# Weight statistics and ternary weights of the last feed-forward layer, placed elsewhere; its closing output groups regrouped

## The diff under test

The sums of |w1| and |w2| move into stage 2: 128 loads of 256 KB, issued by GpSimd through two small buffers, each summed by VectorE, five to each half step of the blocks; the means are formed in the first tile of stage 3. The first eight weight pieces are loaded when stage 3's matmuls are through. w1's pieces are now ordered so that the first eight hold a quarter of the hidden channels; the first tile starts on one quarter, and the rest of w1 and w2 is made ternary beside it. "Below" is computed by ScalarE (a sign, then a rectifier) for two pieces of three and by GpSimd for the third. In a step of stage 4 the first four output groups stand among the last 20 hidden groups and four close the step; the next tile's maximum and scale are formed under these. Some buffers become smaller, single or separate.

```diff
+        def wsum_of(h, oc):
+            i = 5 * (h - 2) + {0: 0, 1: 1, 3: 2, 5: 3, 6: 4}.get(oc, 1000)
+            return i if h >= 2 and 0 <= i < 128 else None
+        def wsum_load(e, i):
+            if i >= 2:
+                e.wait_ge(S["p4ab"], i - 1)
...
+            e.dma_start(stg[i % 2][:], src).then_inc(S[f"wp{i % 2}"], 16)
+        def vector_wsum(e, h, oc):
...
+            e.tensor_reduce(parts[:, i:i + 1], stg[i % 2][:], AXX, ALU.add, apply_absolute_value=True).then_inc(S["p4ab"], 1)
...
         def p2_gpsimd(e):
             prep_lora_load(e, 1)
-            for u in range(DCH, 6 * DCH):
-                if u % DCH == 0 and u > DCH:
-                    prep_lora_load(e, u // DCH)
+            for u in range(DCH, 2 * DCH):
                 prep_mult(e, u)
-                if u == 43:
-                    p2_residual(e, 0)
-            e.wait_ge(S["dqa"], 6 * DCH)
...
+            wsum_load(e, 0)
+            wsum_load(e, 1)
+            for h in range(2 * NK):
+                gpsimd_wsum(e, h, (0, 1))
+                for u in units_of(h)[:1]:
...
+                    prep_mult(e, u)
+                gpsimd_wsum(e, h, (3, 5, 6))
+                for u in units_of(h)[1:]:
+                    prep_mult(e, u)
...
+                if h in (18, 20, 22, 24, 26):
+                    p2_residual(e, (h - 18) // 2)
...
             sync_x_spill(e, 3)
+            e.wait_ge(S["p3mm"], 40 * NT)
+            for i in range(8):
+                wq_load(e, i)
             sync_x_spill(e, 4)
...
-            for i in range(32):
-                scalar_wsum(e, i)
...
-                src = io["w1T"].rearrange("(c p) w -> p c w", p=128)[:, i // 4, (i % 4) * 1024:(i % 4 + 1) * 1024]
+                src = io["w1T"].rearrange("(c p) w -> p c w", p=128)[:, i % 8, (i // 8) * 1024:(i // 8 + 1) * 1024]
...
+        def scalar_wq_below(e, i):
+            if i % 3 == 2:
+                return
...
+            e.activation(wa[i % 3][:], st2[i % 8][:], AF.Sign, bias=wsc[:, k:k + 1], scale=-1.0).then_inc(S["p4wa"], 1)
...
+            e.activation(wa[i % 3][:], wa[i % 3][:], AF.Relu).then_inc(S["p4wa"], 1)
+        def gpsimd_wq(e):
...
+            for i in range(2, 64, 3):
...
+                e.tensor_scalar(wa[2][:], st2[i % 8][:], wsc[:, k:k + 1], None, ALU.is_lt,
...
-        H0 = 16
+        H0 = 12
...
-            n = 32 - H0
-            for oc in range(8):
-                out += [ys[oc]] + hs[H0 + n * oc // 8:H0 + n * (oc + 1) // 8]
-            return out
+            n = (32 - H0) // 4
+            for oc in range(4):
+                out += [ys[oc]] + hs[H0 + n * oc:H0 + n * (oc + 1)]
+            return out + ys[4:]
...
-        CPAT = {17: 0, 25: 1, 31: 2}
+        CPAT = {15: 0, 24: 1}
...
         def tensor_h(e, t, hc):
+            if t == 0 and hc % 8 == 0:
+                e.wait_ge(S["p4wq"], hc + 8)
...
         def p4_tensor(e):
-            e.wait_ge(S["p4wq"], 32)
...
                     if kind == "y":
                         tensor_y(e, s, i)
+                        if s + 1 < JB and i == 5:
+                            tensor_c_max(e, s + 1)
+                        if s + 1 < JB and i == 6:
+                            tensor_c_scale(e, s + 1)
...
         def p4_vector(e):
-            for i in range(0, 32, 2):
-                vector_wq_pair(e, i)
...
+            for i in range(8):
+                wq_final(e, i)
...
                     vector_conv(e, s + 1, i)
-                    if s == -1 and i % 2 == 1:
-                        vector_wq_pair(e, 32 + i - 1)
-                    if s >= 0 and i == 2:
-                        vector_c_scale(e, s)
+                    if s == -1:
+                        for p in range(8 + 7 * i // 4, 8 + 7 * (i + 1) // 4):
+                            wq_final(e, p)
                     if s >= 0:
                         for k in range(16):
-                            if min(5 + k, H0 - 1) == i:
+                            if min(k, H0 - 1) == i:
                                 vector_c_round(e, s, k)
...
+                    if i == 31:
+                        vector_conv_end(e, s + 1)
+                        vector_c_part(e, s + 1, 2)
+                        vector_c_part(e, s + 1, 3)
```

More of the change, by code:

```diff
@@ L249, in build_fused @@
             xn = sb(s2, "xn", [128, DCH * ST], BF16)
+            parts = sb(s2, "wparts", [128, 128], F32)
+            with scope() as s:
+                stg = [sb(s, f"wst{i}", [128, 512], F32) for i in range(2)]
             s1b = sb(s2, "s1b", [128, ST], F32)
@@ L270, in build_fused @@
             xq = [sb(s4, f"p4xq{i}", [128, DCH * TW], BF16) for i in range(2)]
-            rb1 = [sb(s4, f"p4rb{i}", [128, TW], F32) for i in range(2)]
+            rb1 = sb(s4, "p4rb", [128, TW], F32)
             hring = sb(s4, "p4h", [128, 5 * TW], BF16)
-            acc = sb(s4, "p4acc", [128, 6 * OW], F32)
+            acc = sb(s4, "p4acc", [128, 4 * OW], F32)
             with scope() as s:
-                wa = [sb(s, f"wa{i}", [128, 1024], BF16) for i in range(2)]
+                wa = [sb(s, f"wa{i}", [128, 1024], BF16) for i in range(3)]
             tmp = sb(s4, "p4tmp", [128, 4 * OW], F32)
+            ytmp = sb(s4, "p4yt", [128, 2 * OW], F32)
             s2b = sb(s4, "p4s2", [128, OW], F32)
@@ L729, in p2_sync, with gpsimd_wsum @@
                 p2_reload(e, t)
+        def wsum_of(h, oc):
[4 more added lines that the diff above has]
+                e.wait_ge(S["p4ab"], i - 1)
+            if i < 64:
+                src = io["w1T"].rearrange("(c p) w -> p c w", p=128)[:, i // 8, (i % 8) * 512:(i % 8 + 1) * 512]
+            else:
+                src = io["w2T"].rearrange("(c p) w -> p c w", p=128)[:, (i - 64) // 2, (i % 2) * 512:(i % 2 + 1) * 512]
+            e.dma_start(stg[i % 2][:], src).then_inc(S[f"wp{i % 2}"], 16)
+        def vector_wsum(e, h, oc):
+            i = wsum_of(h, oc)
+            if i is None:
+                return
+            e.wait_ge(S[f"wp{i % 2}"], 16 * (i // 2 + 1))
+            e.tensor_reduce(parts[:, i:i + 1], stg[i % 2][:], AXX, ALU.add, apply_absolute_value=True).then_inc(S["p4ab"], 1)
+        def gpsimd_wsum(e, h, ocs):
+            for oc in ocs:
+                i = wsum_of(h, oc)
+                if i is not None and i + 2 < 128:
+                    wsum_load(e, i + 2)
         def p2_reload(e, t):
@@ L754, in p2_gpsimd @@
             prep_lora_load(e, 1)
-            for u in range(DCH, 6 * DCH):
-                if u % DCH == 0 and u > DCH:
-                    prep_lora_load(e, u // DCH)
+            for u in range(DCH, 2 * DCH):
                 prep_mult(e, u)
-                if u == 43:
-                    p2_residual(e, 0)
-            e.wait_ge(S["dqa"], 6 * DCH)
[L762 to L765, removed]
+            wsum_load(e, 0)
[3 more added lines that the diff above has]
+                for u in units_of(h)[:1]:
+                    if u % DCH == 0:
+                        prep_lora_load(e, u // DCH)
+                    prep_mult(e, u)
+                gpsimd_wsum(e, h, (3, 5, 6))
+                for u in units_of(h)[1:]:
+                    prep_mult(e, u)
+                if h == 21:
+                    e.wait_ge(S["dqa"], 6 * DCH)
+                    e.dma_start(Wv[:].rearrange("p (c w) -> p c w", c=DCH),
+                                io["WvT"].rearrange("(c p) w -> p c w", p=128)).then_inc(S["p3wv"], 16)
+                if h in (18, 20, 22, 24, 26):
+                    p2_residual(e, (h - 18) // 2)
             wu = io["WuT"].rearrange("(c p) w -> p c w", p=128)
@@ L1155, in tensor_ln_var @@
                 e.wait_ge(S["x3e2"], nx)
+            if which == "2" and t == 1:
+                e.wait_ge(S["p4ws"], 2)
             for ch in range(DCH):
@@ L1224, in vector_xn, with tensor_wmean, vector_wtotal, vector_wmean @@
                             ALU.mult).then_inc(S["p3xn"], 1)
+        def tensor_wmean(e):
+            e.wait_ge(S["p4ws"], 1)
+            e.wait_ge(S["p3va"], 1)
+            e.matmul(ps_tx[:, 0:2], onesf[:], wsc[:, 0:2], start=True, stop=True).then_inc(S["p4wm"], 1)
+        def vector_wtotal(e):
+            e.wait_ge(S["p4ab"], 128)
+            e.tensor_reduce(wsc[:, 0:2], parts[:].rearrange("p (m i) -> p m i", m=2), AXX, ALU.add).then_inc(S["p4ws"], 1)
+        def vector_wmean(e):
+            e.wait_ge(S["p4wm"], 1)
+            e.tensor_scalar(wsc[:, 2:4], ps_tx[:, 0:2], 1.0 / 4096.0, 1e-5, ALU.mult, ALU.max).then_inc(S["p4ws"], 1)
+            e.wait_ge(S["p4ws"], 2)
+            e.tensor_scalar(wsc[:, 4:6], wsc[:, 2:4], 0.5, None, ALU.mult, ALU.bypass).then_inc(S["p4ws"], 1)
+            e.tensor_scalar(wsc[:, 6:8], wsc[:, 2:4], -0.5, None, ALU.mult, ALU.bypass).then_inc(S["p4ws"], 1)
+            e.tensor_scalar(wsc[:, 8:10], wsc[:, 2:4], 1.0 / 127.0, None, ALU.mult, ALU.bypass).then_inc(S["p4ws"], 1)
         def vector_x_max(e, t):
@@ L1376, in p3_tensor @@
                         tensor_ln_var(e, LNE["2", t + 1])
```

(153 more changed lines are left out.)

91 lines of the change are left out of this document (25 added, 66 removed), and 4 rows, old and new, of the table SEMS.

## The computation

```python
def act_quant(x):
    scale = 127.0 / jnp.clip(jnp.max(jnp.abs(x), axis=-1, keepdims=True), 1e-05)
    return jnp.clip(jnp.round(x * scale), -128, 127) / scale
def weight_quant(w):
    scale = 1.0 / jnp.clip(jnp.mean(jnp.abs(w)), 1e-05)
    return jnp.clip(jnp.round(w * scale), -1, 1) / scale
h = bit_linear(x, w1)                       # 1024 -> 4096, quantized x and w1
h = depthwise_conv1d(h, conv_w, conv_b)     # 3 taps
h = silu(h)
y = bit_linear(h, w2)                       # 4096 -> 1024
x = _layernorm(x + y)
```

## Where the time went without the edit

| what | us |
|---|---|
| median of 3 runs (lowest, highest) | 2509.65 (2493.52, 2512.21) |
| the profiled execution's own time, beside its span | 2478.47, 2476.9 |
| PE, VectorE, ScalarE, GpSimd busy in the span | 1596.9, 1436.2, 965.2, 681.0 |
| 720 to 1000 (280 us, end of stage 2, start of stage 3): PE, VectorE busy | 236.61, 151.19 |
| 1370 to 1400, 1400 to 1430, 1430 to 1490, 1490 to 1600: PE busy | 0.00, 5.16, 5.16, 0.56 |
| 1600 to 2000 (400 us): PE, VectorE, ScalarE, GpSimd busy | 254.62, 345.56, 122.52, 153.75 |
| 2000 to 2360 (360 us): the same | 260.62, 308.05, 131.87, 112.55 |
| one scaling of a hidden group on VectorE (L1787), one tap (L1796) | 0.481, 0.667 |

### One profiled run, no edit

How to read it: one execution, slowest core, us unless ns; L and a number is a source line. 1 busy time by engine, 2 the same in 40 slices (tenths; PEclk the granted TensorE clock), 3 DMA queues, 4 the chain that set the end, 5 groups by cost and what they waited for, 6 DMA issues and landing times.

```text
span 2476.9 us, 32970 instructions; the slowest of 8 cores (2456.3 to 2476.9 us)
## 1 busy us (share of the span) xinstructions
PE 1596.9 (64%) x10168; PEld 1018.2 (41%) x10168; DVE 1436.2 (58%) x2260; ACT 965.2 (39%) x1617; POOL 681.0 (27%) x549
## 2 busy tenths in 40 slices
PE   0655568588979799878786000053777678578575
PEld 0444423244434444434443000032556567466464
DVE  0222176355545655465662221689788888889882
ACT  0202136586856553453533233022233343343331
POOL 0143320123232400013112211664323323323324
PEclk9976568889998899989898555566789788788787
DMA  9398943444348360010112678653001010110011
GB/s 213 82 177 179 188 131 73 114 120 133 104 112 158 89 103 1 1 28 13 36 41 81 167 211 277 225 180 105 16 12 41 6 46 18 29 46 6 30 35 34
DMA packets 105004, 226.78 MB, mean 92 GB/s; under 512 B 8960, under 2 KB 56192, under 8 KB 98816
## 3 DMA queue, kind: packets, MB, share of 16 engines
q1 hardware_dynamic: 87664, 145.69, 20.7%
q0 software_dynamic: 10512, 45.42, 11.0%
q10 hardware_dynamic: 6656, 33.56, 4.4%
HBM read 239.52 MB, written 30.54 MB: 109 GB/s over the span
## 4 chain that ended last, share of the span: by engine, by line
PE 35%; DVE 18%; DMA 16%; issue 12%; ACT 8%; POOL 6%; SPq 1%; another core or an unknown queue 1%; DVEq 1%; ACTq 0%; POOLq 0%
PE p4pm L1693 8%; PE p4pm L1681 6%; DVE p4acc L1796 5%; DMA sbf<-sTe_i 4%; PE psm L1370 4%; PE psm L834 4%; PE psm L1365 3%; PE psm L812 3%; DMA xqd<-xqb 3%; DMA qb<-qTw_i 2%; POOL p4tmp L1998 2%; DMA wst<-w2T_i 2%; DVE p4c L1835 2%; DVE p4h L1787 2%; POOL wa L1576 2%
## 5 line engine op out<-in xcount | busy, mean ns | idle before, releaser
L1681 PE MATMUL p4pm<-p4xq,p4w1q 128*128 128x260 bf16 x2048 | 310.1, 315 | 141.8 <-DVE p4w1q L1584 94.2
L1901 ACT ACTIVATE p4acc<-p4h,cb,cw 128x256 f32<-128x256 bf16 x256 | 152.2, 599 | 557.1 <-DVE p4h L1787 557.1
L1796 DVE SCALAR_TENSOR_TENSOR p4acc<-p4h,cw,p4acc 128x256 f32<-128x256 bf16 x512 | 320.1, 667 | 0.0
L1681 PEld LDWEIGHTS p4pm<-p4xq,p4w1q 128*128 128x128 bf16 x2048 | 227.1, 112 | 209.4 <-issue 152.0
L1693 PE MATMUL p4pm<-p4c,p4w2q 128*128 128x256 bf16 x2048 | 256.2, 284 | 51.7 <-DVE p4c L1835 49.5
L1693 PEld LDWEIGHTS p4pm<-p4c,p4w2q 128*128 128x128 bf16 x2048 | 202.4, 101 | 97.6 <-issue 70.6
L637 POOL TENSOR_TENSOR tst<-tst,sbf 128x512 f32<-128x512 f32 x96 | 122.9, 1289 | 417.2 <-ACT tst L629 287.6
L1998 POOL TENSOR_TENSOR p4tmp<-p4c,p4s 128x512 f32<-128x512 bf16 x128 | 151.4, 1191 | 265.1 <-ACT p4s L1918 175.1
L812 PE MATMUL psm<-xa,w2b 128*128 128x412 bf16 x960 | 183.0, 348 | 13.7 <-ACT xa L1019 11.9
L834 PE MATMUL psm<-VB,w2b 128*128 128x412 bf16 x960 | 182.6, 347 | 7.8 <-DVE w2b L656 4.1
L1787 DVE SCALAR_TENSOR_TENSOR p4h<-p4pm,wscale,p4rb 128x260 bf16<-128x260 f32 x256 | 122.6, 481 | 59.1 <-PE p4pm L1681 58.5
(11 more groups left out here) (193 smaller groups left out, 2739.1 us busy)
## 6 DMA issues: line engine op xcount, KB each, us to landing
qb<-qTw_i SPq DMA_DIRECT2D x96, 256.0 KB, 3.6
sbf<-sTe_i SPq DMA_DIRECT2D x96, 256.0 KB, 3.7
xspill<-X SPq DMA_DIRECT2D x10, 1648.0 KB, 14.2
xbin<-xpre_i POOLq DMA_DIRECT2D x16, 1024.0 KB, 24.0
wst<-w1T_i ACTq DMA_DIRECT2D x16, 1024.0 KB, 11.8
wst<-w2T_i ACTq DMA_DIRECT2D x16, 1024.0 KB, 11.8
wst<-w1T_i SPq DMA_DIRECT2D x32, 512.0 KB, 5.7
wst<-w2T_i SPq DMA_DIRECT2D x32, 512.0 KB, 3.9
```

Of the source, the lines that this page charges most:

```text
L1681: mm = e.matmul(ps4[g % 4][:], w1q[:, ch * DH + hc * 128:ch * DH + (hc + 1) * 128], xq[t % 2][:, ch * TW:(ch + 1) * TW], start=(ch == 0), ...
L1796: e.scalar_tensor_tensor(a, hslot(G)[:, 2 * k:2 * k + OW], tap(hc, k), a, ALU.mult, ALU.add).then_inc(S[f"p4t{k}"], 1)
L1901: e.activation(aslot(G), hslot(G)[:, 0:OW], AF.Identity, bias=cb4[:, hc:hc + 1], scale=tap(hc, 0)).then_inc(S["p4in"], 1)
```

## Timing with the edit

The edit saved 0.9% of the run time.

The changed kernel took 2473.54 us (median of 12 runs) against 2509.59 for the kernel before. The ratio is 0.991, 95% interval 0.988 to 0.994: faster by about 0.9%, where 6% was forecast. In some executions the cores of one die show a lower granted clock and the time is longer; every ratio here compares the others alone, so it is not the quotient of the two medians. The profiled execution's span is 2465.2 us.

The account below looks back on a forecast made before the run. It took VectorE to limit the first tile and TensorE the feed-forward blocks. Gains of 145 + 20 + 12 less 12 made 165 us, 155 kept for handovers: 2352 us forecast, range 2310 to 2415.

Parts of the forecast that it names:

- The work of the sums: Beside the feed-forward blocks: 128 sums of 512 elements, some 0.6 us each, 77 us of VectorE.
- VectorE had room: In the feed-forward blocks: bound by TensorE (237 of 280 us busy), with VectorE only 54% busy.
- the 12 us counted for stage 2: Feed-forward blocks: loss expected from placing 77 us of VectorE sums beside TensorE-bound work.
- The gain before and in the first tile: After the attention block: sums gone, w1's pieces beside the first tile; stage ends near 1590 instead of 1735, 145 us gained.
- the limit of the first tile: First tile beside w1's pieces: VectorE's finals 81, scaling and taps 58, maxima 16, together 155 us.
- The steady steps and the last step: Seven mixed steps and the last: maximum and scale under four output groups remove TensorE's 81.6 us waiting; 20 and 12 counted.
- 105 us in the closing groups: Slower case, seven mixed steps: closing output groups starve VectorE by 15 us in each.
- The slower case: Whole kernel: all 77 us of sums delay evictions, closing groups cost 105, first stage gains only 145; some 2545 us.
- the 155 it kept: Whole kernel: gain kept from the 165 us sum of terms, the rest left for handovers.

## Looking back

### Why the prediction was wrong

The forecast was 2352 us, 6% faster; the kernel took 2473.54, 0.9% faster. The main cause of the measured outcome: moving the weight sums into stage 2 cost there almost what it saved later. With the loads and the sums of stage 2 left out, and all else changed, the kernel took 2357 us, 0.947 of the time before; with them it took 0.991. Those 4.4%, about 110 us, are the price of 128 loads of 256 KB and of the waits tied to them; the sums on data already in place cost nothing measurable.

- **The work of the sums** was estimated at 77 us from a 1024-element operation and measured 87. It did not matter: with the sums alone, on data already in place, the ratio was 0.949, not to be told from 0.947. That VectorE had room was right.
- **The step that failed is the 12 us counted for stage 2.** The prediction gave it as the sums' work beside a TensorE-bound stage. Stage 3 began 127 us later in the mean of the eight cores (874.7 to 1002.1) and 144.3 us later on core 7. The prediction treated the sum as an operation with a duration; in an engine's fixed order it is first of all a wait for a transfer, and the transfer was not priced at all. Its picture of the stage came from 720 to 1000 us, where TensorE was busy 237 of 280 us, but more than two fifths of this stretch is stage 3 already. In stage 2 itself, before the change, ScalarE on core 7 waited 79.9 us for loads of the dequantization. Of the 127 us the sums' work took about 7 (885.4 to 892.5 when the sums were added alone) and GpSimd's new program perhaps 12 (873.5 to 885.4). The rest came of two things, of about the same size:
  - *The two-buffer ring.* GpSimd issued a load only once the sum two before it was done, and VectorE, whose evictions stand behind that sum, waited for the load: 177.6 us of idle time of VectorE before the sums, once 24.18 us in one piece while a 4 MB weight load was under way that GpSimd had issued 3 us earlier. With the same loads and sums but no wait between them the ratio went from 0.991 to 0.971 and the start of stage 3 from 1002.1 to 941.6, 60 us; with three buffers instead of two, everything computed, the ratio was 0.974.
  - *The 33.5 MB of traffic.* Uncoupled from the sums, the loads still cost 2.2 to 2.4% (0.971 against 0.949 with the sums alone and 0.947 with neither), which is 49 us at the start of stage 3 (892.5 to 941.6); issued from ScalarE instead of GpSimd, without sums, they cost 2.3% (0.970). On core 7 the DMA rate of the stretch rose from 116 to 165 GB/s, and the dequantization's own loads landed in 4.9 to 5.2 us, where the runs without the added loads had 3.6 to 4.0. Those loads go through two buffers too, each waiting for its use, so a longer landing can delay them in turn. In both of these runs the issuing engine also waited for its own ring (GpSimd 157 us, ScalarE 40 us, each on the slowest core), so how much of it is slowed transfers and how much the issuer's standing was not separated further.

  The Trainium skill, page "DMA: Bandwidth & Descriptors", section "Issuing engines are not separate DMA queues", says that DMAs from ScalarE, SyncE and GpSimd run on the same 16 DMA engines and interleave. By that rule a change of the issuer cannot hide such traffic; the runs agree, 0.971 from GpSimd and 0.970 from ScalarE. The Trainium skill, "Trainium Kernel Development and Optimization", section "Best Practices", advises "Double-buffer for performance"; two buffers were there, and here a third was worth 1.8 points (0.991 to 0.974). A refill passed through the order of two engines, which is the likely reason.
- **The gain before and in the first tile** was sized at 145 us by VectorE's durations. On core 7, from stage 3's last matmul to the first output group, 416.4 us became 285.7: 131 gained, 132 in the mean of the eight cores. VectorE was named as the limit of the first tile, and it was busy 147 of the 160 us from 1600 on. Right in mechanism, 10% too large.
- **The steady steps and the last step** were given 20 + 12 us for taking the maximum and scale out of TensorE's way. From the first to the last output matmul the gain was 10.8 us, with nothing more behind it. TensorE's wait for the maxima, which was to go, stayed for the most part: in that stretch of core 7 it was 65.5 us before and 53.8 after. That the closing output groups would not starve VectorE by 15 us a step held: the stretch did not grow.
- **The slower case** named the sums' 77 us on the path and 105 us in the closing groups. Neither came, and the loss that did come was not in it.
- With the loads and sums out, the rest of the change gives 5.3%, against the 7% that 145 + 20 + 12 us would be of the profiled execution. The forecast fails in stage 2 and, less, in the steps. Its own arithmetic is 2 to 3 us off besides: 2509.65 less the 155 it kept is 2355, not 2352, and its slower case adds up to 2547, not 2545.

Left open: GpSimd's new program in stage 2 ties its multiplications and additions to half steps of the blocks, and what that costs is not resolved. With no loads and sums, putting its old program back gave 0.943 against 0.947, with overlapping intervals; stage 3 began 12 us earlier in the mean of the cores, with single cores both ways. The stage 3 starts are of one profiled execution each, so their differences of some 10 us are weak; in those of 49 and 60 us every core of the one run lies beyond every core of the other.

### What to carry to other kernels

Work that is moved beside a busy stage "because the engine has room" is priced by its wait, not by its duration: look for what it must wait for, who issues that, and what stands behind it in the same engine's order. A ring of two whose refill needs engine A to finish, engine B to issue and a transfer to land makes A and B walk in step, and a large transfer under way at that moment stops both, as the 4 MB load did here for 24 us. And count the bytes: a stage that already waits for small loads through small rings can pay for additional traffic in latency. Here it paid at 165 GB/s, where the same core moved 278 in a later stretch.

### What the runs showed of the hardware

A reduction of 512 float32 elements on VectorE took 679 ns in the mean of 128, so 87 us in all. 70 us more of VectorE work in 440 us changed the number of TensorE's matmuls by less than the cores differ (24 of 1798). The median landing time of the dequantization's 256 KB loads was 3.6 to 4.0 us where a core moved about 115 GB/s in stage 2, and 4.7 to 5.2 us where it moved 165 to 180, all eight cores doing the same. A 256 KB load issued 3 us behind a 4 MB load of the same engine landed after 26.9 us, where the median of its kind was 3.7. The same issuer was not needed for that: 256 KB loads issued by ScalarE 1.4 to 3.9 us behind a 4 MB load of GpSimd and a 1.6 MB load of SyncE landed after 17.3 to 27.1 us, where the median of all of them was 4.7.
